# Expert steps at other ticks of a woven batch, and the second layer's weights on SyncE's queue

## The chip, the cores and the metric

One core of one Trainium2 chip runs the whole kernel. The metric is the device time of one execution in microseconds (us), as a median of several runs. TensorE is written PE, VectorE DVE, ScalarE ACT, GpSimd POOL and SyncE SP, as the profile writes them.

## The reference, cut to what matters

Two layers of the same form, x + attention(xn) * silu(ffn(xn)) with xn = layernorm(x), on x of shape (8, 256, 256), float32. In the first layer the feed-forward part is a mixture of 16 experts of which each row takes 4; in the second it is a dense one with quantised weights.

```python
x = L0_attn_x                                   # (8, 256, 256)
xn = _layernorm(x, axis=-1)
s = _L0_attn_ref(xn, L0_attn_Wq, L0_attn_Wk, L0_attn_Wv, L0_attn_Wo)   # 32 heads of 8, 8 key groups, causal
g = _silu(_L0_ffn_ref(xn, ...))                                         # experts
x = x + s * g
...
    logits = t @ gate_w.T + gate_b
    vals, idx = jax.lax.top_k(logits, TOP_K)                            # 4 of 16
    h = jnp.einsum('mh,eoh->emo', t, w1) + b1[:, None, :]               # first product, 256 -> 512
    a = jnp.minimum(h[..., ::2], LIMIT)
    b = jnp.clip(h[..., 1::2], -LIMIT, LIMIT)
    act = a * jax.nn.sigmoid(ALPHA * a) * (b + 1.0)
    y = jnp.einsum('emi,edi->emd', act, w2) + b2[:, None, :]            # second product, 256 -> 256
...
xn = _layernorm(x, axis=-1)
s = _L1_attn_ref(xn, ...)                                               # 16 heads of 16, causal
g = _silu(_L1_ffn_ref(xn, ...))     # (wq - 128) * scale as weights, 256 -> 704 -> 256
x = x + s * g
```

## The kernel before, in words

`layer0` sorts the 2048 rows by expert into 79 blocks of 128 rows, each block for one expert, and then walks over 8 batches (one batch is one of the 8 sequences of 256 rows). Batch 0 carries the sorting beside its attention. Batches 1 to 6 are one loop body (`batches`, a loop from 1 to 7) and carry 12 blocks each; batch 7 carries the last 7. `layer1` follows after a barrier.

Inside a batch each engine has its own program, and each program is two generators that `weave` interleaves by ticks: at each tick the attention gives one piece, and then the experts give as many pieces as the table `EXPERTS_AT` says for that tick. All five engines use the same table, so it sets the order of the work on every engine's queue. Engines run their queues in order; semaphores join them.

A batch has 70 ticks of attention. On PE they are: ticks 0 to 4, five fills of transposes for q and k (L593, L600); ticks 5 to 28, the **row pass**, 24 fills of scores (L613 to L618) in a ring of four banks, whose maxima DVE takes one by one (L1133); tick 29, the **turn of the maxima** (L624), which DVE copies (L1138, L1139) and SP sends with eight small DMAs into the tile `shift` (L326); ticks 30 to 61, twelve **key fills** (L668 to L676), six of each half of the heads, with ACT's exponentials (L852) and POOL's causal masks (L458) behind them; the **first context** (L632 to L638) at tick 47, after the seventh key fill, and the **second context** at tick 62, after all; then the **tail**: the next batch's xn turned (L562) at tick 63 and projected (L571) at 65, the context turned (L649) at 51, 55, 64 and 67, and the output product (L706) at 69. In the tail DVE normalises the context (L1108, L1110: the third quarter at 64, the last at 67), and rotates and stacks the next batch's q and k (`rotate` at 65 and 67, L1062 to L1071; `stack` at 66 and 68, L1078 to L1082).

A block k of the experts gives four pieces, named here by what PE does:

- **H**k, first product (L734, L736). DVE then takes the two halves from the bank (L1179, L1180) and ACT the tanh (L897), as parts of the same piece.
- **T**k, the activated rows turned (L744); ACT copies them out (L902).
- **R**k, the rows of block k turned (L717); ACT copies them (L887); POOL gathers the rows of block k+2 (L368, L371, L372). In the piece R(k+1) stands DVE's activation of block k (L1188, L1192), which T of block k waits for.
- **Y**k, second product (L754, L756); ACT copies it (L911) and SP stores it (L347).

The pieces come in the order R0, H0, R1, H1, T0, R2, Y0, H2, T1, R3, Y1, ... H11, T10, Y10, T11, Y11. Y waits for ACT's copy of T, and ACT's copy of T of one block stands in ACT's queue behind the tanh of the next block.

In batch 7, when POOL has given its last block's pieces, it runs `layer1_loads` in its queue between two key fills: it waits until all 79 blocks are stored, issues eight indirect DMAs for the second layer's first rows (L411) and six DMAs for its weights (L421), and only then goes on with the masks. After the batches POOL and DVE subtract 128 from the quantised weights (L500, L1219). In batch 7 DVE also works out the gates of all rows (L933 to L947) between the third and the last normalisation of the context.

```python
        for _ in range(steps.get(tick, 0) if attending else 1):
            beside = beside and next(other, "end") != "end"
```

## Time and profile before

| what | value |
|---|---|
| median of 3 runs | 1187.64 us (1186.84 to 1192.09) |
| the profiled execution, its own time | 1188.77 us |
| its span from first to last instruction | 1187.0 us |
| mean granted PE clock | 0.944 of full |
| PE busy | 970.6 us (82%) |
| PE's weight loads busy | 596.6 us (50%) |
| DVE busy | 668.3 us (56%) |
| ACT busy | 428.6 us (36%) |
| POOL busy | 317.2 us (27%) |

Busy time is that of one engine over the whole span; a matmul's end is modelled, and an engine can be busy and yet be waited for by nobody. Which wait counts is read from single stretches: the six batches of the loop stand from about 121 us to 675 us, batch 7 from there to 766 us, and the second layer from about 769 us to the end.

### The profile page before, as it was taken

What the parts mean: (1) busy time and instruction counts of PE and PEld (TensorE: products, weight loads), DVE (VectorE), ACT (ScalarE), POOL (GpSimd) and SP (SyncE); (2) the same over time, 40 slices, a digit from 0 to 9 for tenths busy, and PEclk for the clock granted to TensorE, in tenths of its full rate; (3) what the DMA queues carried; (4) which work ended last, traced back from release to release, by engine and by line L of the source; (5) the groups of instructions that cost most, each with busy time, mean ns of one, the idle gap of its engine ahead of it and who ended that gap; (6) DMA issues with size and microseconds to landing.
All of it is one profiled execution on the core that took longest, in us unless ns stands there. A gap on an engine that the chain in (4) does not pass through costs nothing. (4 is left out here: it accounts for less than half of the span.)

```text
span 1187.0 us, 18469 instructions
## 1 busy us (share of the span) xinstructions
PE 970.6 (82%) x5203; PEld 596.6 (50%) x5204; DVE 668.3 (56%) x1676; ACT 428.6 (36%) x854; POOL 317.2 (27%) x565
## 2 busy tenths in 40 slices
PE   1976888887888897797897886349989999899997
PEld 0633534543543553543553553126767667676675
DVE  7666734643652562571472480367677586676862
ACT  2343343343343334324325324014343443434333
POOL 5024333143233234224224216342121222112000
PEclk9966998999999999999999997569999999999999
DMA  8530110110110110110110113211111110101000
GB/s 298 199 144 1 47 45 28 45 41 22 44 46 27 44 37 27 49 41 27 44 41 31 40 33 104 77 52 33 31 27 32 40 32 31 32 27 44 19 10 10
DMA packets 35645, 59.32 MB, mean 50 GB/s; under 512 B 7072, under 2 KB 29728, under 8 KB 35104
## 3 DMA queue, kind: packets, MB, share of 16 engines
q0 software_dynamic: 7584, 21.96, 6.5%
q1 hardware_dynamic: 26400, 23.38, 6.0%
q10 hardware_dynamic: 1632, 13.63, 3.0%
q8 instruction: 14, 0.23, 0.1%
q14 instruction: 15, 0.12, 0.0%
HBM read 41.45 MB, written 16.91 MB: 49 GB/s over the span
## 5 line engine op out<-in xcount | busy, mean ns | idle before, releaser
L1179 DVE TENSOR_SCALAR expert_work<-bank 128x256 f32<-128x256 f32 x79 | 33.5, 424 | 266.5 <-PE bank L736 264.7
L736 PE MATMUL bank<-large,expert_work 128*128 x316 | 148.9, 594 | 0.0
L1133 DVE TENSOR_REDUCE nmax<-ring 128x2 f32<-128x512 f32 (+1 forms) x192 | 119.2, 682 | 4.2 <-PE ring L618 3.1
L852 ACT ACTIVATE shared<-ring 128x1024 f32<-128x1024 f32 x96 | 97.3, 1027 | 49.1 <-PE ring L676 27.2
L368 POOL COPY rows_no<-block_tokens 128x1 uint32 (+1 forms) x79 | 15.3, 194 | 309.2 <-PE bank L717 296.9
L897 ACT ACTIVATE expert_work<-expert_work 128x256 f32<-128x256 f32 x79 | 32.9, 417 | 177.9 <-DVE expert_work L1179 177.9
L1561 PE MATMUL bank<-xnT,large 128*128 128x256 f32 (+1 forms) x384 | 92.9, 381 | 0.0
L372 POOL DMA_INDIRECT rows_in<-normed_rows,rows_no x79 | 80.6, 1021 | 16.4 <-issue 9.7
L756 PE MATMUL bank<-w,expert_work 128*128 x316 | 84.0, 388 | 0.0
L458 POOL TENSOR_SCALAR_AFFINE_SELECT shared<-shared 128x512 f32<-128x512 f32 (+1 forms) x96 | 83.4, 886 | 0.0
L736 PEld LDWEIGHTS bank<-large,expert_work 128*128 128x128 f32 x316 | 57.8, 191 | 42.8 <-issue 39.1
L1561 PEld LDWEIGHTS bank<-xnT,large 128*128 128x128 f32 (+1 forms) x384 | 65.9, 182 | 12.7 <-issue 3.4
L911 ACT ACTIVATE expert_work<-bank 128x256 f32<-128x256 f32 x79 | 30.7, 389 | 111.1 <-PE bank L756 86.1
L1643 ACT ACTIVATE p<-ring 128x512 f32<-128x512 f32 x96 | 54.7, 596 | 35.6 <-PE ring L1511 26.2
L617 PE MATMUL ring<-kT,qT 128*128 128x512 f32 x128 | 67.0, 550 | 0.0
L1388 POOL TENSOR_TENSOR ready<-ready 128x1 f32<-128x1 f32 x56 | 12.0, 214 | 194.5 <-DVE nmax L1794 52.0
L1794 DVE TENSOR_REDUCE nmax<-ring 128x2 f32<-128x512 f32 (+1 forms) x96 | 60.2, 683 | 2.5 <-PE ring L1468 1.8
L1673 ACT ACTIVATE htanh<-bank,s_gate 128x256 f32<-128x256 f32 (+1 forms) x48 | 22.7, 474 | 107.8 <-PE bank L1561 107.6
L1390 POOL DMA_INDIRECT large<-expert_rows,rows_no x56 | 56.0, 999 | 9.5 <-issue 2.9
L453 POOL TENSOR_TENSOR ready<-carrier 128x1 f32<-128x1 f32 x64 | 14.3, 223 | 160.2 <-ACT shared L852 160.0
L756 PEld LDWEIGHTS bank<-w,expert_work 128*128 128x128 f32 x316 | 53.8, 190 | 5.1
L632 PE MATMUL ring<-shared,v 128*32 128x512 f32 x128 | 21.1, 735 | 39.1 <-POOL shared L458 39.1
(255 smaller groups left out, 2084.7 us busy)
## 6 DMA issues: line engine op xcount, KB each, us to landing
expert_rows<-expert_work SPq DMA_DIRECT2D x79, 128.0 KB, 1.7
large<-in_w ACTq DMA_DIRECT2D x2, 4096.0 KB, 20.2
w<-in_w ACTq DMA_DIRECT2D x2, 2048.0 KB, 10.3
attention_rows<-s_sb SPq DMA_DIRECT2D x9, 256.0 KB, 2.1
large<-attention_rows SPq DMA_DIRECT2D x9, 256.0 KB, 2.7
normed_rows<-w SPq DMA_DIRECT2D x8, 256.0 KB, 16.5
out_x<-dout SPq DMA_DIRECT2D x8, 256.0 KB, 2.2
shift<-nmaxT SPq DMA_DIRECT2D x96, 6.0 KB
```

The source lines that it names most:

```text
L372: nc.gpsimd.indirect_dma_start(rows_in[:, u, :], None, t_rows, bass.IndirectOffsetOnAxis(rows_no[:, u:u + 1], 0)).then_inc(gathered[u], 16)
L458: nc.gpsimd.affine_select(o, o, [[0, o.shape[1]], [1, P]], ALU.is_ge, 0.0, base=0, channel_multiplier=-1).then_inc(s["masked"], 1)
L617: pe.matmul(o[:], qT[:, hj, P:T], kT[:, hj // 4, 2 * u - 2:2 * u, :], start=True, stop=False)
L736: ins = pe.matmul(HB[:], rowsT[:, c * P:(c + 1) * P], w1[:, c, bass.ds(e * 2 * I, 2 * I)], start=False, stop=(c == KC - 1))
L756: ins = pe.matmul(YB[:, 0:D], actT[:, c * P:(c + 1) * P], w2[:, c, bass.ds(e * D, D)], start=False, stop=(c == KC - 1))
L852: act.activation(dst, PAIR[slot].rearrange("p (g n) -> p g n", g=2), ACT.Exp, scale=float(HD0) ** -0.5).then_inc(s["probs"], 1)
L1133: V.tensor_reduce(dst, src, AX.X, ALU.max, negate=True).then_inc(s["row_max"], 1)
L1179: V.tensor_scalar(gate, HB[:, 0:I], LIMIT, 0.5, ALU.min, ALU.mult).then_inc(s["gate_in"], 1)
L1390: nc.gpsimd.indirect_dma_start(rows[:, c, :], None, y_rows, bass.IndirectOffsetOnAxis(rows_no[:, c:c + 1], 0)).then_inc(s["rows_in1"], 16)
L1561: ins = pe.matmul(HIDDEN[c % 2][0:r, n * T:(n + 1) * T], w[:, k, c * P:c * P + r], xnT[:, k, :], start=(k == 0), stop=(k == KC - 1))
L1643: act.activation(dst.rearrange("p j q -> p (j q)"), S[f_ % 2][:], ACT.Exp, scale=float(HD1) ** -0.5).then_inc(s["probs1"], 1)
L1794: V.tensor_reduce(dst, src, AX.X, ALU.max, negate=True).then_inc(s["row_max1"], 1)
```

## The change

The table `EXPERTS_AT` is written anew: the same pieces in the same order, at other ticks. The six DMAs for the second layer's weights go from POOL's queue to SP's, behind the store of the last block, on a semaphore of their own (`layer1_weights`); the eight indirect DMAs for the first rows stay on POOL, but now stand after the last batch instead of inside it (`layer1_rows`). POOL's and DVE's conversions wait accordingly. SP waits for `y_stored` of all blocks before the weights.

```diff
-    EXPERTS_AT = {0: 1, 1: 1, 2: 1, 3: 1, 4: 2, 6: 1, 8: 1, 10: 1, 12: 1, 14: 1, 16: 1, 18: 1, 20: 1, 22: 1, 24: 1, 26: 1, 28: 1,
-                  29: 5, 31: 1, 33: 1, 35: 1, 37: 1, 39: 1, 41: 1, 43: 1, 45: 1, 48: 1, 51: 1, 54: 1, 57: 1,
...
+                  62: 2, 63: 2, 64: 2, 65: 2, 67: 2, 69: 2}
...
+                    if blocks == BLOCKS - (B - 2) * BPB:
+                        sp.wait_ge(s["y_stored"], 1 + 16 * BLOCKS)
+                        coming, full = layer1_data(m), HID // P
+                        columns = "(c p) n -> p c n"
+                        for dst, src in ((coming["raw_gate"], a["w_gate"].rearrange(columns, p=P)),
...
+                            sp.dma_start(dst, src).then_inc(s["layer1_weights"], 16)
+                        yield
...
-            def layer1_loads():
+            def layer1_rows():
...
-                    pool.dma_start(dst, src).then_inc(s["layer1_in"], 16)
...
-                    if last:
-                        layer1_loads()
-                        yield
-
...
-            pool.wait_ge(s["layer1_in"], 16 * (QT * TOPK + 6))
+            layer1_rows()
+            pool.wait_ge(s["layer1_in"], 16 * QT * TOPK)
+            pool.wait_ge(s["layer1_weights"], 16 * 6)
...
-            dve.wait_ge(s["layer1_in"], 16 * (QT * TOPK + 6))
+            dve.wait_ge(s["layer1_weights"], 16 * 6)
```

In words, by ticks, for a batch of the loop (line numbers of the changed kernel are 1 higher on PE, ACT and DVE, and 3 or 12 higher in POOL's part):

- ticks 0 to 28: the same 18 pieces; the k transposes at tick 4 now stand ahead of H1, and T0, R2 stand in the row pass instead of ahead of it; the last of them, T3 and R5, come at tick 25 (before at 26 and 28).
- tick 29: before Y3, H5, T4, R6, Y4 in one row; now Y3, H5, and T4, R6 after the first key fill, Y4 after the second.
- ticks 36 to 61: before Y5, H7, T6, R8, Y6 (37 to 45), H8, T7, R9, Y7 (48 to 57); now H6, T5, R7, Y5, H7, T6, R8 (36 to 45), Y6, H8, T7, R9, Y7, H9 (48 to 59).
- ticks 62 to 70: before H9 to Y11 with T8, R10, Y8, then T9, R11, Y9, then T10, Y10, then T11, Y11 (T8 and Y8 have one piece of attention between them, the other pairs none); now T8, R10 / Y8, H10 / T9, R11 / Y9, H11 / T10 / Y10, T11 / Y11, with one piece of attention at each stroke but the last.

PE's queue around the second context of a loop batch: the last key fill, Y7 (L754), the context (L632 to L638), H9 (L734) and the turn of xn (L562), T8 (L744) and R10 (L717) before,

```order
L671 MATMUL ring<-qT,kT 128x512 x2
L676 MATMUL ring<-shift,ones_at 128x512 x2
L754 MATMUL bank<-bias,pick 128x256
...
L632 MATMUL ring<-shared,v 32x512 x4
L635 MATMUL ring<-shared,v 32x512 x4
L638 MATMUL ring<-shared,v 32x512 x4
...
L734 MATMUL bank<-bias,pick 128x512
...
L562 MATMUL ring<-ident,xn 128x128 x4
L744 MATMUL bank<-ident,expert_work 128x128 x2
...
L717 MATMUL bank<-ident,rows_in 128x128 x2
```

and the same place of the changed kernel:

```order
L672 MATMUL ring<-qT,kT 128x512 x2
L677 MATMUL ring<-shift,ones_at 128x512 x2
L755 MATMUL bank<-bias,pick 128x256
...
L735 MATMUL bank<-bias,pick 128x512
...
L633 MATMUL ring<-shared,v 32x512 x4
L636 MATMUL ring<-shared,v 32x512 x4
L639 MATMUL ring<-shared,v 32x512 x4
L745 MATMUL bank<-ident,expert_work 128x128 x2
...
L718 MATMUL bank<-ident,rows_in 128x128 x2
...
L563 MATMUL ring<-ident,xn 128x128 x4
```

H9 has moved from behind the second context to ahead of it, and T8 and R10 ahead of the turn of xn.

POOL's queue ahead of that context: the masks of the eleventh key fill (two instructions), the gather that goes with R9, and the mask of the twelfth key fill, before,

```order
L458 AFFINE_SELECT shared<-shared 128x4x128 x2
...
L368 COPY rows_no<-block_tokens 128x1
...
L371 TENSOR_TENSOR carrier<-carrier 128x1
L372 DMA rows_in<-normed_rows,rows_no 128x256
...
L453 TENSOR_TENSOR ready<-carrier 128x1
L458 AFFINE_SELECT shared<-shared 128x1024
```

and now:

```order
L380 COPY rows_no<-block_tokens 128x1
...
L383 TENSOR_TENSOR carrier<-carrier 128x1
L384 DMA rows_in<-normed_rows,rows_no 128x256
...
L456 TENSOR_TENSOR ready<-carrier 128x1
L461 AFFINE_SELECT shared<-shared 128x4x128 x2
...
L461 AFFINE_SELECT shared<-shared 128x1024
```

The gather no longer stands between the two masks, but ahead of both.

DVE's queue in the tail, from the last instruction of the first `rotate`: before, the two takes of H10 (L1179, L1180), the first `stack`, the activation of block 10 (L1188, L1192) and the last normalisation (L1108, L1110),

```order
L1071 TENSOR_TENSOR shared<-shared 128x320
...
L1179 TENSOR_SCALAR expert_work<-bank 128x256
L1180 TENSOR_SCALAR expert_work<-bank 128x256
L1078 CAST shared<-shared 128x32x16
L1079 CAST shared<-shared 128x16x8
...
L1081 TENSOR_TENSOR shared<-shared 128x16x8
L1082 TENSOR_TENSOR shared<-shared 128x32x16
L1188 SCALAR_TENSOR_TENSOR expert_work<-expert_work 128x256
L1192 SCALAR_TENSOR_TENSOR expert_work<-expert_work 128x256
...
L1108 RECIPROCAL rec<-bank 128x16
...
L1110 TENSOR_TENSOR cx<-bank,rec 128x4x4x8
```

and now, where the two takes are those of H11:

```order
L1072 TENSOR_TENSOR shared<-shared 128x320
...
L1180 TENSOR_SCALAR expert_work<-bank 128x256
L1181 TENSOR_SCALAR expert_work<-bank 128x256
L1079 CAST shared<-shared 128x32x16
L1080 CAST shared<-shared 128x16x8
...
L1082 TENSOR_TENSOR shared<-shared 128x16x8
L1083 TENSOR_TENSOR shared<-shared 128x32x16
...
L1109 RECIPROCAL rec<-bank 128x16
...
L1111 TENSOR_TENSOR cx<-bank,rec 128x4x4x8
```

The takes of H11, which before came after the second `rotate`, now stand ahead of the first `stack` and of the last normalisation.

## Rows read from the trace of the kernel before

**Rows 1.** Windows, one loop batch: busy us, PEclk, DMA share, GB/s.

```profile
306.00:398.30 92.30, 77.52 (x370) 42.18 (x370) 44.77 (x104) 34.12 (x71) 28.36 (x56) 0.98 0.12 37
```

**Rows 2.** Groups by line, PE, 306 to 398.3: busy, mean ns | idle before <-releaser.

```profile
L754 PE MATMUL bank<-bias,pick 128*128 128x256 bf16 x12 | 3.4, 280 | 5.4 <-ACT expert_work L902 5.4
...
L613 PE MATMUL ring<-kT,qT 128*128 128x512 f32 x8 | 4.3, 533 | 1.4 <-DVE kT L1121 1.4
...
L632 PE MATMUL ring<-shared,v 128*32 128x512 f32 x16 | 2.1, 605 | 3.6 <-POOL shared L458 3.6
```

**Rows 3.** Windows, the first and the second context of that batch.

```profile
357.98:360.90 2.92, 2.78 (x26) 0.67 (x24) 0.00 (x0) 0.07 (x1) 0.72 (x1) 1.00 0.28 90
...
373.83:378.24 4.41, 4.41 (x24) 0.87 (x25) 0.00 (x0) 0.00 (x0) 0.00 (x0) 0.61 0.00 0
```

**Rows 4.** Timeline ahead of the second context: start, us, engine, line [idle before].

```profile
369.57 1.41 POOL L458 TENSOR_SCALAR_AFFINE_SELECT shared<-shared 128x512 f32<-128x512 f32 x2
370.93 0.18 POOL L368 COPY rows_no<-block_tokens 128x1 uint32 x1
...
372.68 1.09 POOL L458 TENSOR_SCALAR_AFFINE_SELECT shared<-shared 128x1024 f32<-128x1024 f32 x1
...
373.83 1.07 PE L632 MATMUL ring<-shared,v 128*32 128x512 f32 x8 [3.58 <-POOL shared L458]
```

**Rows 5.** Timeline in the tail: H11, T10 and Y10 with ACT's copy.

```profile
390.60 0.38 PE L734 MATMUL bank<-bias,pick 128*128 128x512 bf16 x1
...
392.53 0.38 PE L744 MATMUL bank<-ident,expert_work 128*128 128x128 f32 x2
...
394.05 0.37 ACT L902 ACTIVATE expert_work<-bank 128x256 f32<-128x256 f32 x1
...
394.47 0.28 PE L754 MATMUL bank<-bias,pick 128*128 128x256 bf16 x1 [1.56 <-ACT expert_work L902]
```

**Rows 6.** Groups by line, PE, the tail alone (378.24 to 399.5).

```profile
L754 PE MATMUL bank<-bias,pick 128*128 128x256 bf16 x4 | 1.1, 283 | 3.7 <-ACT expert_work L902 3.7
```

**Rows 7.** Timeline in batch 0, which has no expert blocks: maxima, shift DMAs, first key fill.

```profile
63.91 0.42 PE L624 MATMUL bank<-ident,nmax 128*32 128x128 f32 x2 [1.76 <-DVE nmax L1133]
...
65.06 5.14 SPq L326 DMA_DIRECT2D shift<-nmaxT  x8
...
67.76 0.79 PE L668 MATMUL ring<-qT,kT 32*128 32x512 f32 x2 [3.43 <-DMA shift<-nmaxT]
```

**Rows 8.** Timeline, DVE: an activation after the row pass; a stack and its follower.

```profile
338.31 0.41 DVE L1188 SCALAR_TENSOR_TENSOR expert_work<-expert_work 128x256 f32<-128x256 f32 x1
...
388.57 0.42 DVE L1078 CAST shared<-shared 128x512 fp32r<-128x512 f32 x1
...
390.19 0.42 DVE L1188 SCALAR_TENSOR_TENSOR expert_work<-expert_work 128x256 f32<-128x256 f32 x1
```

**Rows 9.** Timelines of batch 7: POOL, ACT and PE around its second context.

```profile
726.16 0.96 POOL L411 DMA_INDIRECT large<-expert_rows,slots  x1 [1.86 <-DMA expert_rows<-expert_work]
...
744.28 1.09 POOL L458 TENSOR_SCALAR_AFFINE_SELECT shared<-shared 128x1024 f32<-128x1024 f32 x1
...
735.36 1.02 ACT L852 ACTIVATE shared<-ring 128x1024 f32<-128x1024 f32 x1 [1.11 <-PE ring L676]
...
745.43 1.94 PE L632 MATMUL ring<-shared,v 128*32 128x512 f32 x8 [10.12 <-POOL shared L458]
...
761.60 3.78 PE L706 MATMUL bank<-w_o,cx 128*128 128x256 f32 x8 [7.83 <-DVE cx L1110]
```

**Rows 10.** Timelines where POOL and DVE meet, and POOL's conversion of weights.

```profile
367.29 1.09 POOL L458 TENSOR_SCALAR_AFFINE_SELECT shared<-shared 128x1024 f32<-128x1024 f32 x1
...
367.32 1.33 DVE L1192 SCALAR_TENSOR_TENSOR expert_work<-expert_work 128x256 f32<-128x256 f32 x1
...
95.66 8.63 POOL L458 TENSOR_SCALAR_AFFINE_SELECT shared<-shared 128x512 f32<-128x512 f32 x1
...
747.65 3.79 POOL L500 TENSOR_SCALAR large<-large 128x1408 f32<-128x1408 int32 x1 [2.28 <-DMA large<-in_wo]
```

More of the change, by code:

```diff
@@ L174, in layer0 @@
     HEAD_TICKS, TAIL_TICKS = 4, 8
-    EXPERTS_AT = {0: 1, 1: 1, 2: 1, 3: 1, 4: 2, 6: 1, 8: 1, 10: 1, 12: 1, 14: 1, 16: 1, 18: 1, 20: 1, 22: 1, 24: 1, 26: 1, 28: 1,
-                  29: 5, 31: 1, 33: 1, 35: 1, 37: 1, 39: 1, 41: 1, 43: 1, 45: 1, 48: 1, 51: 1, 54: 1, 57: 1,
-                  62: 1, 63: 2, 64: 1, 65: 1, 66: 3, 67: 1, 68: 3, 69: 2}
+    EXPERTS_AT = {0: 1, 1: 1, 2: 1, 4: 1, 7: 2, 9: 1, 11: 1, 13: 2, 15: 1, 17: 1, 19: 2, 21: 1, 23: 1, 25: 2,
+                  29: 2, 31: 2, 33: 1, 36: 1, 39: 2, 42: 1, 43: 1, 45: 2, 48: 1, 50: 1, 53: 2, 56: 1, 59: 1,
+                  62: 2, 63: 2, 64: 2, 65: 2, 67: 2, 69: 2}
     ROUTE_AT = {0: 1, 1: 1, 2: 2, 3: 2, 4: 1, 6: 1, 8: 1, 10: 1, 33: 1, 40: 1, 45: 1, 46: 1, 56: 1, 61: 1, 65: 1, 70: 1}
@@ L190, in layer0 @@
         s = sems(nc, ctx, ["consts_in", "experts_in", "parts", "set", "bias_steps", "gate_steps", "exp_in", "exp_out",
-                           "experts_known", "gathered_even", "gathered_odd", "layer1_in", "blocks_known",
+                           "experts_known", "gathered_even", "gathered_odd", "layer1_in", "layer1_weights", "blocks_known",
                            "cleared", "ones_set", "shaped", "scaled", "vec", "weighted", "t_made", "stored_even", "stored_odd",
@@ L348, in experts @@
                             yield
+                    if blocks == BLOCKS - (B - 2) * BPB:
[3 more added lines that the diff above has]
+                        for dst, src in ((coming["raw_gate"], a["w_gate"].rearrange(columns, p=P)),
+                                         (coming["raw_up"], a["w_up"].rearrange(columns, p=P)),
+                                         (coming["raw_down"][:, 0:full, :], a["w_down"][0:full * P, :].rearrange(columns, p=P)),
+                                         (coming["raw_down"][0:ROWS[-1], full, :], a["w_down"][full * P:, :]),
+                                         (coming["w_qkv"], a["wqkv1"].rearrange(columns, p=P)),
+                                         (coming["w_o"], a["wo1"].rearrange(columns, p=P))):
+                            sp.dma_start(dst, src).then_inc(s["layer1_weights"], 16)
+                        yield
                 if blocks:
@@ L412, in layer1_loads @@
                                                 bass.IndirectOffsetOnAxis(m["slots"][:, i, k:k + 1], 0)).then_inc(s["layer1_in"], 16)
-                full = HID // P
-                columns = "(c p) n -> p c n"
-                for dst, src in ((coming["raw_gate"], a["w_gate"].rearrange(columns, p=P)),
-                                 (coming["raw_up"], a["w_up"].rearrange(columns, p=P)),
-                                 (coming["raw_down"][:, 0:full, :], a["w_down"][0:full * P, :].rearrange(columns, p=P)),
-                                 (coming["raw_down"][0:ROWS[-1], full, :], a["w_down"][full * P:, :]),
-                                 (coming["w_qkv"], a["wqkv1"].rearrange(columns, p=P)),
-                                 (coming["w_o"], a["wo1"].rearrange(columns, p=P))):
-                    pool.dma_start(dst, src).then_inc(s["layer1_in"], 16)
             coming = layer1_data(m)
```

## The prediction, as it was put on record

> **What bounds the kernel now.** I read the windows by batch first, then PE's groups inside one loop batch, then the timeline at the places where PE waits. The six loop batches are copies of each other, 92.3 us each, and make up almost half of the span. In one of them PE is busy 77.5 us, DVE 44.8, ACT 34.1, POOL 28.4, and the DMA engines 12% [rows 1]. So PE is the bound, and what can be won is the 14.8 us in which it is not busy, plus what it does at a low clock. The reader should look for who ends PE's idle time: 5.4 us before Y, ended by ACT's copy of the turned rows; 3.6 us before a context, ended by a mask of POOL; 1.4 us before the first fill of the row pass, ended by DVE's copy of k [rows 2]. These three are 10.4 of the 14.8.
>
> The 3.6 us are one wait, at the second context [rows 4]. Behind it that context takes 4.41 us at a granted clock of 0.61, where the first one takes 2.92 us at 1.00 [rows 3]: PE had waited, and part of what followed ran at 1.2 instead of 2.4 GHz. In batch 7 the same place waits 10.12 us, since POOL issues DMAs there first [rows 9].
>
> **The change part by part, per loop batch.** No instruction is added to or taken from a loop batch; only waits can change.
>
> *Second context.* Two things move. H9 now stands ahead of it: from the start of an H to what follows is 1.93 us (390.60 to 392.53) [rows 5]. And the gather of R9, which stood between POOL's last masks and held the last one from 370.93 to 372.68, 1.75 us, is now ahead of both [rows 4], in a stretch where POOL waits for ACT. Together 3.68 us against a wait of 3.58. If only H9 helped, 1.65 would be left; I take 0.2 left, so +3.4 (bounds +1.9 and +3.6). The exponential of the last key fill and its mask remain as a chain, so I do not take more.
>
> *Clock.* Without that wait the context should take the time of the first: 4.41 - 2.92 = +1.5 [rows 3] (bounds 0, if another wait does the same, and +1.5).
>
> *Key part, from the turn of the maxima to the first context.* Of the 5.4 us before Y, 3.7 lie in the tail [rows 2, 6], so 1.7 lie here; the table puts key fills between turn and product. But ACT's copy of a turn now stands behind an exponential of 1.02 us [rows 9] that itself waits for a key fill; for Y4 and Y5 I charge half of one each, 1.0 in all. A new wait comes at the first key fill. It needs the DMAs into `shift`; in batch 0, with nothing in between, 3.85 us pass from the turn of the maxima (63.91) to that fill (67.76), and there PE's idle time is put down to this DMA [rows 7]. Before, Y3, H5, T4, R6 and Y4 covered that. Now it is Y3 and H5 alone: 1.93 for H, about 1.1 for Y (an estimate: half as many columns as H), 0.2 for the turn itself (half of its 0.42 is passed before the next can start, an estimate), 3.2 in all. So 0.6 us of shift wait. Sum 1.7 - 1.0 - 0.6 = +0.1 (bounds -0.9, if Y waits as much as before and the shift wait comes on top by 0.9, and +1.7). Behind the first key fill PE holds T4 and R6, so POOL's gather is late by the same; POOL is idle there. SP's store of Y3 still goes out behind the eight DMAs, 5.14 us [rows 7], as before.
>
> *Start and row pass.* With the k turn ahead of H1, the copies of k are made under H1's 1.93 us [rows 5], so the 1.4 us at the first fill goes [rows 2]. But DVE takes 24 maxima there, and two activations that lay outside now lie between them: that of block 1, which came ahead of the first maximum, and that of block 4, which came after the last one, at 338.31 [rows 8]. Each is two instructions of 0.41, in all 1.7 us. PE ends the row pass by waiting for the last maximum. DVE can use some of the earlier start, and what it did after the last maximum (0.8) no longer holds the copy of the maxima; I take +0.3 (bounds -0.3, all 1.7 on the path, and +1.4).
>
> *Tail.* The 3.7 us before four Ys [rows 6] should mostly go, since attention work now lies between T and Y: the pattern before is T10 at 392.53, ACT's copy only at 394.05 (the tanh of the next block comes first in its queue), Y10 at 394.47 [rows 5]. But three new ones come. T8 now follows the context directly, and ACT first empties the context (1.0 us, taken as the exponential of the same size [rows 9]): about 0.8 before Y8. T11 now comes straight behind Y10 and waits until ACT has copied that one: about 0.7, and as much again before Y11. And the output product waits for the last normalisation, which on DVE now stands behind the takes of H11 and a whole `stack`, 1.62 us (388.57 to 390.19) [rows 8]. From the end of H11, DVE needs two takes of 0.4 (each as one instruction of rows 8), the stack's 1.6, and a normalisation, about 0.7 with the time to see H11's end (an estimate: two small instructions): 3.1. PE has T10 and a turn of twice its width to do, 0.6 (an estimate from T10's 0.38 [rows 5], part of which overlaps). So 2.4 to 2.5 us of wait in place of none. New waits 0.8 + 1.4 + 2.4 = 4.6 against 3.7; I take -0.7, since ACT's copies are counted a little late each (bounds -2.5 and +1.5). Queued behind the output product are Y10, T11, Y11; nobody but PE itself and the next batch waits for these.
>
> Sum per loop batch: 3.4 + 1.5 + 0.1 + 0.3 - 0.7 = +4.6 us. Six batches: 27.6 us.
>
> **Batch 7.** Its second context starts at 745.43, when POOL's last mask is made (744.28 plus 1.09); ACT's last exponential ends at 736.38 [rows 9]. POOL's queue was full of DMA issues from 726.16 on. With the weights on SP and the rows behind the masks, the last mask can follow its exponential: 736.4 plus 1.1, and the context at about 737.7: +7.7 us. The weights start as soon as before, and are needed only after the gates. The eight gathers come behind the masks, and then the conversion of the weights, 3.79 us [rows 10], which in the trace lay where DVE waited for PE.
>
> Now it falls on DVE's gates, for whose end the output product waits (7.83 us of idle [rows 9]). Does it hold DVE up? One pair of rows says yes: an activation issued at 367.32, 0.03 us after a mask on POOL had begun, took 1.33 instead of 0.42 us, and ended about when the mask did [rows 10]. Another says that POOL can be the one that is held: a mask that elsewhere takes half of 1.41 [rows 4] took 8.63 beside an unbroken run of DVE work in batch 0 [rows 10]. Cost between 0 and 3.8. DVE's gates wait for each other, which leaves gaps for POOL to start in, so I take the whole 3.8. Net +3.9 (bounds +3.9 and +7.7). The Trainium skill, "SBUF — State Buffer", section "Who interferes with whom", gives the same as a rule: "Issue order, not op shape, decides who blocks", and the second one waits out the whole instruction, if DVE reads two inputs from SBUF or uses both port pairs. By that rule the gates stop for the conversion once; the 1.33 us row agrees with it, and the net is 3.9.
>
> **The sum.** 27.6 + 3.9 = 31.5 us from the profiled execution's 1188.77 gives 1157.3. That execution lies 1.1 above the median of the runs, so on the median's scale 1156.
>
> **The rivals.** (a) *The tail takes more than I give it*: the output product's wait and the chain Y10, T11, Y11 come near their bound, 1.8 us more a batch. For it: DVE's queue now stands still for H11 with a finished `rotate` behind it. Against: PE has no other user of DVE there. 4.6 - 1.8 = 2.8 a batch: 16.8 + 3.9, about 1167. (b) *The low clock stays*, since the new wait at the output product (2.4) is nearly as long as the one that went (3.58). Against: it is a third shorter, and the tail's waits of up to 1.56 [rows 5] drew no dip: the batch's clock of 0.98 [rows 1] is 1.8 us lost in 92.3, and the second context alone, 0.39 of 4.41, accounts for 1.7 of it. 3.1 a batch: 18.6 + 3.9, about 1165. (c) *The conversion does not touch DVE*: 3.8 less, about 1152. (d) *The change moves waits and removes none*: the chains over ACT and DVE set a batch's length, and PE waits elsewhere; only batch 7 gains: 1187.6 - 3.9, about 1184, within 0.5%. Against: PE's order alone made the waits of 3.58 and 5.4. (e) *Slower*: place, the output product; the wait brings PE to half clock, and, with the short waits for row copies at the next batch's start, it stays there. At half clock every us costs about half (1.5 of 4.41 [rows 3], of which some was at full). It eats the 4.6 us from about 10 us of half clock a batch on; at 15 us the loss is 2.9 a batch, 17.4 - 3.9, about 1201. Against: one short dip a batch is all that a longer wait caused.
>
> **How the numbers follow.** My sum, with (c) as its upper end, 0.60; (a) 0.13; (b) 0.13; (d) 0.08; (e) 0.06. The likeliest is 1156. For the range: gains of 2.5 to 7 us a batch (the bounds of the terms do not all fall on one side) and 3.9 to 7.7 at the end give 1169 to 1138. That takes in (a), (b) and (c) and leaves (d) and (e) out. Half a per cent, 5.9 us, is about what a measurement here can tell from no change. Faster by more: 0.86; within: 0.08; slower: 0.06.
>
> **What would show it.** Right: a batch of about 87.7 us; no wait over 0.5 us before the second context, which takes 2.9 us at clock 1.00; a wait of 2 to 2.5 us before the output product, ended by DVE's normalisation; some 0.6 us before the first key fill, ended by the shift DMA; batch 7's context at its last mask, 8 us sooner after the last exponential, and one DVE instruction of the gates that takes about 4 us. Wrong: a batch still near 92 us with PE idle 14 us, or granted clocks below 0.9 in the tail.

## The result and the profile after

| | before | after |
|---|---|---|
| median of the runs taken side by side | 1189.87 us (1186.84 to 1196.65) | 1146.53 us (1146.46 to 1148.28) |
| ratio, with its 95% interval | | 0.963 (0.959 to 0.968) |
| span of the profiled execution | 1187.0 | 1144.8 |
| mean granted clock | 0.944 | 0.942 |
| loop batches 1 to 6, store of `s_sb` to store of `s_sb` | 553.8 | 516.6 |
| batch 7, the same way | 91.0 | 86.0 |

The kernel is 3.7% faster, 43 us by the medians and 42.2 by the spans. The forecast was a gain of 31.5 us, 1156 us, with a range of 1138 to 1169. Cut at the stores, the spans divide the gain into 37.2 us in the loop (forecast 27.6) and 5.0 in batch 7 (forecast 3.9); of the rest, the part ahead of the loop is 0.6 shorter and the part behind batch 7 is 0.5 longer, which adds up to 0.1.

These cuts favour the loop, since the new table leaves T11 and Y11 of a batch behind its store. PE's first fill of batch 7 shows it, before and after; the stores ahead of it stand at 675.08 and 637.32:

```profile
676.29 0.60 PE L593 MATMUL ring<-ident,shared 128*128 128x128 f32 x4
```

```profile
640.00 0.60 PE L594 MATMUL ring<-ident,shared 128*128 128x128 f32 x4
```

From the first fill of batch 1 (121.69 and 121.12) to that of batch 7 the gain is 35.7 us, or 5.95 a batch, and from there to the store of batch 7 it is 6.5.

The first view of after is the window over one loop batch, with three shorter stretches: us, busy us (instructions) of PE, PEld, DVE, ACT and POOL, granted clock, DMA share, GB/s.

```profile
292.05:377.85 85.80, 76.64 (x371) 42.22 (x370) 43.72 (x104) 34.44 (x70) 28.93 (x56) 0.98 0.13 40
...
326.00:330.00 4.00, 4.00 (x9) 1.73 (x9) 0.28 (x2) 0.38 (x1) 0.00 (x0) 0.63 0.02 7
358.00:360.75 2.75, 2.74 (x25) 0.70 (x25) 0.76 (x2) 0.42 (x1) 0.00 (x0) 1.00 0.00 1
...
202.00:206.00 4.00, 4.00 (x13) 2.71 (x11) 3.22 (x10) 0.60 (x1) 0.00 (x0) 0.58 0.00 0
```

Beside [rows 1] the work is the same and the time without PE work is 9.2 us instead of 14.8. The third row is the second context: 2.75 us at full clock, where [rows 3] had 4.41 at 0.61. The clock of the batch is 0.98 as before, though, and the other two rows show where it is now at its lower level, 1.2 GHz, for most of the stretch: about 0.7 us behind the turn of the maxima (PE had waited 2.30 us, at 324.81 it went on), and in batch 1 behind the start of the output product (which had waited 2.40).

The groups of PE by line in that batch answer to [rows 2]: busy us, mean ns | idle just before, and what ended it.

```profile
L735 PE MATMUL bank<-bias,pick 128*128 128x512 bf16 x12 | 4.9, 405 | 1.3 <-ACT expert_work L888 0.8 <-issue 0.4
L745 PE MATMUL bank<-ident,expert_work 128*128 128x128 f32 x24 | 4.8, 283 | 0.6 <-ACT expert_work L912 0.6
...
L614 PE MATMUL ring<-kT,qT 128*128 128x512 f32 x8 | 4.2, 520 | 0.0
...
L755 PE MATMUL bank<-bias,pick 128*128 128x256 bf16 x12 | 3.3, 278 | 1.4 <-ACT expert_work L903 1.4
...
L633 PE MATMUL ring<-shared,v 128*32 128x512 f32 x16 | 2.1, 604 | 0.0
...
L707 PE MATMUL bank<-w_o,cx 128*128 128x256 f32 x8 | 2.0, 392 | 2.4 <-DVE cx L1111 2.4
...
L625 PE MATMUL bank<-ident,nmax 128*32 128x128 f32 x2 | 0.4, 278 | 2.3 <-DVE nmax L1134 2.3
```

The three waits of [rows 2] are 5.4, 1.4 and 3.6 before, and 1.4, 0 and 0 now. Two have grown: the output product waits 2.4, and the turn of the maxima 2.3. The same two groups before:

```profile
L706 PE MATMUL bank<-w_o,cx 128*128 128x256 f32 x8 | 1.9, 379 | 0.0
...
L624 PE MATMUL bank<-ident,nmax 128*32 128x128 f32 x2 | 0.4, 278 | 1.3 <-DVE nmax L1133 1.3
```

The timeline of the tail shows the new wait at the output product as the prediction had added it up: start us, us, engine, line [idle before].

```profile
371.96 0.42 DVE L1180 TENSOR_SCALAR expert_work<-bank 128x256 f32<-128x256 f32 x1 [2.59 <-PE bank L737]
...
372.63 0.42 DVE L1079 CAST shared<-shared 128x512 fp32r<-128x512 f32 x1
...
373.53 0.69 DVE L1083 TENSOR_TENSOR shared<-shared 128x512 fp32r<-128x512 f32 x1
374.34 0.26 DVE L1109 RECIPROCAL rec<-bank 128x16 f32<-128x16 f32 x1
374.63 0.29 DVE L1111 TENSOR_TENSOR cx<-bank,rec 128x128 f32<-128x128 f32 x1
...
374.98 1.99 PE L707 MATMUL bank<-w_o,cx 128*128 128x256 f32 x8 [2.40 <-DVE cx L1111]
```

PE ends H11 at about 371.9. DVE takes it, does a stack from 372.63 to 374.22, then normalises, and PE stands still for all of it but T10 and the last context turn.

In batch 7, the timeline of POOL's conversion and DVE's gates:

```profile
712.08 0.42 DVE L947 TENSOR_TENSOR expert_work<-expert_work 128x256 f32<-128x256 f32 x1
712.48 3.78 POOL L501 TENSOR_SCALAR large<-large 128x1408 f32<-128x1408 int32 x1 [1.91 <-DMA large<-expert_rows,slots]
712.53 0.42 DVE L948 TENSOR_REDUCE gates<-expert_work 128x16 f32<-128x256 f32 x1
712.99 2.89 DVE L946 TENSOR_TENSOR expert_work<-row_of,row_list 128x256 f32<-128x256 f32 x1
...
718.84 3.78 PE L707 MATMUL bank<-w_o,cx 128*128 128x256 f32 x8 [9.84 <-DVE cx L1111]
```

L948, which reduces one input, starts 0.05 us after POOL's conversion and takes its usual 0.42. L946, which has two inputs, starts next and takes 2.89 where its other runs take 0.43; it ends when POOL is nearly done. The output product waits 9.84 us instead of the 7.83 of [rows 9].

### The profile page after: what moved, and what is told of

Read it like the earlier page. It is cut to its first block and busy times, and to the rows that moved or that the text cites. A ratio compares the mean times of both kernels' runs of the same rounds, so it can differ in the third digit from the quotient of the medians.

```text
span 1144.8 us, 18470 instructions
## 1 busy us (share of the span) xinstructions
PE 968.1 (85%) x5203; PEld 599.3 (52%) x5204; DVE 664.7 (58%) x1676; ACT 430.4 (38%) x854; POOL 316.4 (28%) x559
## 5 line engine op out<-in xcount | busy, mean ns | idle before, releaser
L1180 DVE TENSOR_SCALAR expert_work<-bank 128x256 f32<-128x256 f32 x79 | 33.6, 425 | 232.9 <-PE bank L737 232.9
L737 PE MATMUL bank<-large,expert_work 128*128 x316 | 154.1, 611 | 0.0
L757 PE MATMUL bank<-w,expert_work 128*128 x316 | 88.9, 406 | 0.0
L384 POOL DMA_INDIRECT rows_in<-normed_rows,rows_no x79 | 83.9, 1062 | 17.0 <-issue 11.9
L737 PEld LDWEIGHTS bank<-large,expert_work 128*128 128x128 f32 x316 | 60.1, 199 | 48.6 <-issue 41.7
L618 PE MATMUL ring<-kT,qT 128*128 128x512 f32 x128 | 70.8, 587 | 0.0
L757 PEld LDWEIGHTS bank<-w,expert_work 128*128 128x128 f32 x316 | 57.0, 201 | 7.8 <-issue 2.2
L1574 PE MATMUL bank<-large,hid 128*128 128x256 f32 (+1 forms) x192 | 48.8, 383 | 0.0
## 6 DMA issues: line engine op xcount, KB each, us to landing
large<-in_w ACTq DMA_DIRECT2D x2, 4096.0 KB, 19.6
```

Source lines behind the costliest of these rows:

```text
L384: nc.gpsimd.indirect_dma_start(rows_in[:, u, :], None, t_rows, bass.IndirectOffsetOnAxis(rows_no[:, u:u + 1], 0)).then_inc(gathered[u], 16)
L618: pe.matmul(o[:], qT[:, hj, P:T], kT[:, hj // 4, 2 * u - 2:2 * u, :], start=True, stop=False)
L737: ins = pe.matmul(HB[:], rowsT[:, c * P:(c + 1) * P], w1[:, c, bass.ds(e * 2 * I, 2 * I)], start=False, stop=(c == KC - 1))
L757: ins = pe.matmul(YB[:, 0:D], actT[:, c * P:(c + 1) * P], w2[:, c, bass.ds(e * D, D)], start=False, stop=(c == KC - 1))
L1574: ins = pe.matmul(DOWN[:, i * D:(i + 1) * D], hid[0:r, d_ % 2, i * P:(i + 1) * P], w_down[0:r, d_, :], start=(d_ == 0 and i == 0), stop=(d ...
```

## The experiments

The theory going in: a batch is as long as PE's work plus PE's waits, so the gain is the sum of the waits that went, less those that came. The rivals are that the clock, not the waits, decides; that what PE wins in one place it loses in another; and, for batch 7, that the conversion is not what stretches the gate instruction. Each kernel was timed beside the kernel before on the same chip (medians of before in the three groups: 1190.62, 1190.85 and 1191.75 us). Batch 0, which no edit touches, takes 120.7 to 125.1 us up to its store in the thirteen traces, 44 to 58 us of that at the lower clock. So a difference of one to three us between two kernels is read here from the batches of the traces, and not from the medians alone. In the cuts from the table below, the lines are broken so that the place that changes stands out.

"A dip" below is a stretch of the granted clock at its lower level, found with windows of 1 us over the loop batches; almost all are of one length, and one that lasts twice as long counts as two. The kernel before has seven, two of these (one stretch of double length) in batch 1 and one in each later batch; after has eight: five behind the turn of the maxima, three behind the output product.

**e1_table: the table alone.** The edit is the change's first hunk, the table, and nothing else: the second layer's rows and weights stay on POOL's queue in batch 7.

> The new table alone; the second layer's rows and weights are loaded from POOL inside batch 7, as before. Path theory (a batch is as long as PE's work plus PE's waits, and each wait that the table removes comes straight off): the loop batches are those of the changed kernel, 86.4 us a batch and 84.5 for the first, 37 us less in all; batch 7 keeps its wait of about 10 us at the second context and stays near 91. About 1151 to 1153 us. Rival (the table's gain needs the loads out of POOL's queue, or the end takes back what the loop gives): 1160 or more. Rival (the table is worth what was forecast, 4.6 us a batch): about 1160.

Measured: 1154.94 us, ratio 0.970 (0.968 to 0.972). The loop takes 517.2 us, as in after. Batch 7 takes 92.2 against 91.0 before: its wait at the second context is still 10.78 us, and it begins with the T11 and Y11 that the new table leaves behind the store; from its first fill on it is 1.1 us shorter. So the whole loop gain is the table's, and it is more than was forecast. The loop has eight dips, as after has, but four at each of the two places.

**e2_move: the move alone.** The edit is after with the old table.

> The old table with the weights on SP's queue and the rows behind the masks. Path theory: the loop batches stay at 92.3; batch 7's second context comes some 8 us sooner, and one gate instruction of DVE is stretched by 2 to 4 us by POOL's conversion; net 4 to 6 us, about 1182 to 1184. Rival (the conversion does not meet the gates here): 8 us, about 1180. Rival (the output product waits for DVE's gates whatever the context does): within 1 us of before, about 1187.

Measured: 1186.56 us, ratio 0.997 (0.995 to 0.999). The loop batches stay at 92.2, batch 7 takes 85.0 instead of 91.0: 6.0 us. The medians show 4 us, and the spans 3.2: in this trace batch 0 is 3.1 us longer than in that of before. The groups of batch 7 on PE, and then DVE's and POOL's timeline:

```profile
L707 PE MATMUL bank<-w_o,cx 128*128 128x256 f32 x8 | 3.8, 654 | 10.7 <-DVE cx L1111 10.7
...
L633 PE MATMUL ring<-shared,v 128*32 128x512 f32 x16 | 3.0, 833 | 2.9 <-POOL shared L461 2.9
```

```profile
752.11 3.78 POOL L501 TENSOR_SCALAR large<-large 128x1408 f32<-128x1408 int32 x1 [1.83 <-DMA large<-expert_rows,slots]
...
752.20 3.31 DVE L946 TENSOR_TENSOR expert_work<-row_of,row_list 128x256 f32<-128x256 f32 x1
```

The waits at the two contexts fall from 10.6 us in all to 2.9, and the output product's grows by 2.9, as much as the one gate instruction is stretched (3.31 instead of 0.42).

**e3_h9: one piece of the old table moved.**

```diff
-                  29: 5, 31: 1, 33: 1, 35: 1, 37: 1, 39: 1, 41: 1, 43: 1, 45: 1, 48: 1, 51: 1, 54: 1, 57: 1,
-                  62: 1, 63: 2, 64: 1, 65: 1, 66: 3, 67: 1, 68: 3, 69: 2}
+                  29: 5, 31: 1, 33: 1, 35: 1, 37: 1, 39: 1, 41: 1, 43: 1, 45: 1, 48: 1, 51: 1, 54: 1, 57: 1,
+                  59: 1, 63: 2, 64: 1, 65: 1, 66: 3, 67: 1, 68: 3, 69: 2}
```

> The kernel before with one piece moved: H9 at tick 59, ahead of the second context, instead of tick 62. Path theory: 1.93 us of work cover as much of the wait of 3.58, which becomes 1.65; 1.9 us in each of six batches, 11.6 us, about 1176. If the low clock behind that wait goes with it, 1.5 us a batch more, about 1167. Rival (what PE wins at the context it loses in the tail, where T8, R10, Y8 now follow one another without H9): within 3 us of before, about 1187.

Measured: 1171.01 us, ratio 0.982 (0.980 to 0.985), 19.6 us for one number of the table. The wait at the second context, and the windows of three batches:

```profile
368.30 1.07 PE L632 MATMUL ring<-shared,v 128*32 128x512 f32 x8 [1.65 <-POOL shared L458]
```

```profile
300.59:389.23 88.64, 76.07 (x370) 42.05 (x370) 44.87 (x104) 34.06 (x71) 28.12 (x56) 1.00 0.12 39
389.23:477.96 88.73, 76.06 (x370) 42.04 (x370) 44.87 (x104) 34.06 (x71) 28.12 (x56) 1.00 0.12 39
566.49:656.78 90.29, 77.74 (x370) 42.62 (x370) 44.86 (x104) 34.07 (x71) 28.11 (x56) 0.98 0.12 38
```

The wait is 1.65, as worked out. The batch falls from 92.3 to 88.7, of which 1.9 is that wait, 0.4 a Y that no longer waits, and the rest (1.3) about the clock: five of six batches have no dip at all, and the one that has is 1.6 us longer. Its dip stands ahead of the second context, behind a wait of 1.14 us at a key fill that the other five batches have too. The rival that the tail takes it back is out. Here the prediction's clock term (1.5 a batch) is nearly right.

**e4_r9: another piece of the old table moved.**

```diff
-                  29: 5, 31: 1, 33: 1, 35: 1, 37: 1, 39: 1, 41: 1, 43: 1, 45: 1, 48: 1, 51: 1, 54: 1, 57: 1,
+                  29: 5, 31: 1, 33: 1, 35: 1, 37: 1, 39: 1, 41: 1, 43: 1, 45: 1, 48: 1, 51: 2, 57: 1,
```

> The kernel before with one piece moved: R9 at tick 51, so that its gather on POOL stands ahead of the masks of the last two key fills instead of between them. Path theory: the last mask follows its exponential, the wait of 3.58 becomes 1.83; 1.75 us in each of six batches, 10.5 us, about 1177; with the low clock gone as well about 1168. Rival (the gather was hidden, the last mask waits for its exponential): no change, about 1187. Rival (the gather in its new place waits for PE's turn and holds earlier masks): slower, 1190 or more.

Measured: 1189.92 us, ratio 0.999 (0.997 to 1.000): nothing. The wait did shrink, from 3.58 to 2.37 us:

```profile
371.00 0.20 POOL L453 TENSOR_TENSOR ready<-carrier 128x1 f32<-128x1 f32 x1
371.14 1.22 POOL L458 TENSOR_SCALAR_AFFINE_SELECT shared<-shared 128x512 f32<-128x512 f32 x2
...
372.46 1.08 POOL L458 TENSOR_SCALAR_AFFINE_SELECT shared<-shared 128x1024 f32<-128x1024 f32 x1
373.60 0.20 PEld L632 LDWEIGHTS ring<-shared,v 128*32 128x32 f32 x8 [2.77 <-POOL shared L458]
373.60 1.93 PE L632 MATMUL ring<-shared,v 128*32 128x512 f32 x8 [2.37 <-POOL shared L458]
```

The gather now holds the pair of masks ahead of the last one for part of its 1.75 us, so 1.2 of the 1.75 was won. But the trace has ten dips in the loop instead of seven, up to three of them in one batch. Six waits shorter by 1.2 are 7.2 us; three more dips at 1.6 us (what one cost in e3) are 4.8, which leaves 2.4, and the loop of the profiled execution is shorter by that: 551.4 against 553.8. None of the theories had more dips in it. Three of the ten stand ahead of the second context, behind no wait longer than 1.14 us, and the batches of before have the same waits there without a dip.

**e5_h11: after, with H11 later.**

```diff
-                  62: 2, 63: 2, 64: 2, 65: 2, 67: 2, 69: 2}
+                  62: 2, 63: 2, 64: 2, 65: 1, 67: 2, 69: 2}
```

(H11 follows the attention's piece of tick 67 and T10 comes right behind it.)

> The changed kernel with H11 two ticks later (tick 67, behind the last normalisation in DVE's queue and behind the last context turn in PE's) instead of tick 65. Path theory: the output product's wait of 2.40 us, which DVE's takes of H11 and its stack caused, goes, and no other comes, since T11 has the output product and Y10 ahead of it: 2.4 us in each of six batches, 14.4 us, and the dips of the clock that followed that wait (three in the trace) go with it, up to 5 us: 1127 to 1132 us. Rival (the chain from H11 over takes, tanh and activation to T11 and Y11 now ends the batch): most of the 2.4 comes back as a wait before T11, 1142 or more.

Measured: 1127.85 us, ratio 0.948 (0.945 to 0.950), 18.7 us below after. PE's groups in a batch:

```profile
L745 PE MATMUL bank<-ident,expert_work 128*128 128x128 f32 x24 | 4.9, 284 | 0.8 <-DVE expert_work L1193 0.8
L669 PE MATMUL ring<-qT,kT 32*128 32x512 f32 x16 | 4.0, 497 | 1.5 <-ACT shared L853 1.1 <-DMA shift<-nmaxT 0.4
...
L707 PE MATMUL bank<-w_o,cx 128*128 128x256 f32 x8 | 1.9, 379 | 0.0
```

The output product's wait is gone, and the wait of T11 is 0.8 (now for the activation) instead of 0.65. Only three dips are left, all behind the turn of the maxima. With one the batch takes 83.84 us, without 82.9. A dip there costs 0.9, not 1.6, in part because in the batches without it the first key fill waits 0.4 us for the shift DMAs, which the slower H5 otherwise covers. Batch 7 is 0.9 us longer than in after (86.9 against 86.0).

**e6_r5: after, with R5 later.**

```diff
-    EXPERTS_AT = {0: 1, 1: 1, 2: 1, 4: 1, 7: 2, 9: 1, 11: 1, 13: 2, 15: 1, 17: 1, 19: 2, 21: 1, 23: 1, 25: 2,
-                  29: 2, 31: 2, 33: 1, 36: 1, 39: 2, 42: 1, 43: 1, 45: 2, 48: 1, 50: 1, 53: 2, 56: 1, 59: 1,
+    EXPERTS_AT = {0: 1, 1: 1, 2: 1, 4: 1, 7: 2, 9: 1, 11: 1, 13: 2, 15: 1, 17: 1, 19: 2, 21: 1, 23: 1, 25: 1,
+                  29: 3, 31: 2, 33: 1, 36: 1, 39: 2, 42: 1, 43: 1, 45: 2, 48: 1, 50: 1, 53: 2, 56: 1, 59: 1,
```

> The changed kernel with R5, and so DVE's activation of block 4, at tick 29 instead of 25: it leaves the row pass, where DVE's maxima are what PE waits for. Path theory: the wait at the turn of the maxima falls from 2.30 by two instructions of 0.42, to about 1.45; 0.85 us in each of seven batches, 6 us, and if a wait of 1.3 draws no low clock, as in the kernel before, up to five dips of 1.65 us go with it, 8 us: 1132 to 1141 us. Rival (DVE has slack in the row pass and only the last maximum counts): no change, 1145 to 1148. Rival (R5's gather on POOL and T4 come late instead): a new wait at T4 or H7, no gain.

Measured: 1142.31 us, ratio 0.960 (0.956 to 0.963), 4.2 us below after. The groups of a batch:

```profile
L669 PE MATMUL ring<-qT,kT 32*128 32x512 f32 x16 | 4.0, 497 | 2.1 <-ACT shared L853 1.1 <-DMA shift<-nmaxT 0.9
...
L625 PE MATMUL bank<-ident,nmax 128*32 128x128 f32 x2 | 0.4, 278 | 1.7 <-DVE nmax L1134 1.7
```

The wait at the turn fell by 0.6, not 0.85, and 0.9 us of wait for the shift DMAs came in its place. By waits this edit gives nothing; what it gained are the five dips behind the turn, none of which is left (three behind the output product are). The loop is 6.4 us shorter by that; batch 7 takes 88.7 us instead of 86.0, with 34 us of it at the lower clock instead of 29.

**e7_conv: after, with the gate weights converted on DVE.**

```diff
-            nc.gpsimd.tensor_scalar(coming["w_gate"], coming["raw_gate"], -128.0, None, ALU.add)
...
-            for dst, src in ((coming["w_up"], coming["raw_up"]),
+            for dst, src in ((coming["w_gate"], coming["raw_gate"]), (coming["w_up"], coming["raw_up"]),
```

> The changed kernel with the conversion of the gate weights (3.78 us on POOL) moved to DVE, behind its other two conversions' first. Theory (POOL's conversion holds one instruction of DVE's gates, 2.89 instead of 0.43 us, and the output product of batch 7 waits for the gates): all gate instructions are 0.43, the output product's wait falls from 9.84 by 2.5 to about 7.4, and since DVE's own conversion is some 0.6 us and lies beside the output product, the time falls by 2.0 to 2.5 us, to about 1144. Rival (the gate instruction is stretched by something else, the row gathers or the weights' transfers): it stays at 2.9 us, and the time at 1146 to 1147.

Measured: 1144.37 us, ratio 0.961 (0.959 to 0.963), 2.2 us below after. All gate instructions take 0.42 or 0.43 us; one of those that the conversion could have held, from DVE's timeline, and the output product among the groups of batch 7:

```profile
712.63 0.42 DVE L945 TENSOR_TENSOR expert_work<-row_of,row_list 128x256 f32<-128x256 f32 x1
```


```profile
L706 PE MATMUL bank<-w_o,cx 128*128 128x256 f32 x8 | 3.8, 654 | 7.5 <-DVE cx L1110 7.5
```

The wait is 2.3 us shorter, with the eight row gathers and the weights' transfers where they were, and batch 7 takes 83.6 us instead of 86.0. (The intervals of the two ratios overlap; it is the trace that decides.) So it was the conversion that held DVE.

**e8_all: the edits of e5, e6 and e7 together.**

> The three edits together: H11 at tick 67, R5 at tick 29, the conversion on DVE. If each wait comes straight off the path: 14.4 + 6 + 2.3 = 22.7 us less than the changed kernel, about 1124, and with all dips of the low clock in the loop gone (eight of 1.65) down to 1111. Rival (the waits return elsewhere): 1135 or more.

Measured: 1122.57 us, ratio 0.943 (0.940 to 0.945). Its loop takes 497.2 us, that of e5 497.5: as e6 showed, R5's move is worth nothing in waits, and both have three dips. What it has over e5 comes from batch 7, 80.4 us against 86.9: about 2.8 is the output product's wait (7.84 us instead of 10.63), and much of the rest goes with the clock, which is at its lower level for 13 us of this batch instead of 27. The three dips stand elsewhere than in e5: one behind the first key fill, and two at the start of batches 2 and 3, where PE had waited three times, 0.3, 0.8 and 0.5 us. From PE's timeline, and the window behind it:

```profile
207.02 0.44 PE L744 MATMUL bank<-ident,expert_work 128*128 128x128 f32 x2 [0.80 <-DVE expert_work L1192]
```

```profile
208.00:209.00 1.00, 1.00 (x3) 0.85 (x4) 0.00 (x0) 0.00 (x0) 0.00 (x0) 0.50 0.13 41
```

**e9_r9_back: after, with R9's gather between the masks again.**

```diff
-                  29: 2, 31: 2, 33: 1, 36: 1, 39: 2, 42: 1, 43: 1, 45: 2, 48: 1, 50: 1, 53: 2, 56: 1, 59: 1,
+                  29: 2, 31: 2, 33: 1, 36: 1, 39: 2, 42: 1, 43: 1, 45: 2, 48: 1, 50: 1, 53: 1, 54: 1, 56: 1, 59: 1,
```

> The changed kernel with R9 alone at tick 54 instead of 53, so that its gather stands between POOL's masks of the last two key fills again, as before the change; H9 stays ahead of the second context. Theory (the first term of the prediction: H9 covers 1.93 us and the gather's move 1.75, and the wait of 3.58 needed both): the second context waits 1.6 to 1.8 us again; 1.7 in each of six batches, 10 us, about 1156 to 1157, with one or two dips of the clock more or fewer. Rival (H9 alone covers the wait in the new order, since the masks come earlier relative to PE): wait below 0.5 us, 1146 to 1149.

Measured: 1160.92 us, ratio 0.974 (0.971 to 0.977), 14.4 us above after. The wait at the second context, and the windows of a batch:

```profile
364.50 1.06 PE L633 MATMUL ring<-shared,v 128*32 128x512 f32 x8 [1.15 <-POOL shared L461]
```

```profile
297.44:385.94 88.50, 78.24 (x371) 43.50 (x370) 44.36 (x104) 34.41 (x70) 28.56 (x56) 0.96 0.13 39
...
362.00:372.00 10.00, 8.45 (x48) 3.64 (x47) 1.60 (x4) 2.87 (x6) 3.77 (x7) 1.00 0.16 52
381.50:385.50 4.00, 4.00 (x12) 3.02 (x13) 3.58 (x11) 0.33 (x1) 0.00 (x0) 0.57 0.00 0
```

The wait came back at 1.15, less than forecast, since the last masks come earlier relative to PE than in the old table. The context itself runs at full clock. But the dip behind the output product, in three batches of six in after, is now in all six, and the loop has eleven dips. The loop is 11.8 us longer: 6.9 are the six waits, the rest goes with three more dips.

**e10_cover: e8 with PE work moved into the waits.** The cut is against after; from tick 65 on, and in the conversion, the kernel is e8.

```diff
-    EXPERTS_AT = {0: 1, 1: 1, 2: 1, 4: 1, 7: 2, 9: 1, 11: 1, 13: 2, 15: 1, 17: 1, 19: 2, 21: 1, 23: 1, 25: 1, 29: 3, 31: 2,
+    EXPERTS_AT = {0: 1, 1: 1, 2: 1, 4: 1, 7: 2, 9: 1, 11: 1, 13: 2, 15: 1, 17: 1, 19: 2, 21: 1, 23: 1, 28: 1, 29: 5,
```

> The three edits of the run before, and two more moves: T3 at tick 28 (it stands in the wait for the last maximum), and T4, R6 at tick 29 ahead of the first key fill (they stand in the wait for the shift DMAs). Path theory: the wait at the turn of the maxima falls from 1.72 by T3's 0.4 to 1.3, the one at the first key fill from 0.9 by T4's and R6's 0.6 to 0.3; 1.0 us in each of seven batches, 7 us less than the 1122.6 of the three edits: about 1115 to 1117. Rival (T4 then waits for block 4's activation, or Y3 for T3's copy, as long as it saves): 1121 to 1124.

Measured: 1117.97 us (1114.50 to 1118.16), ratio 0.937 (0.934 to 0.940), the fastest of all: 28.6 us below after. A batch, and PE's groups in it:

```profile
365.63:447.70 82.07, 75.28 (x371) 41.76 (x370) 43.76 (x105) 34.39 (x70) 29.18 (x56) 1.00 0.13 42
```

```profile
L667 PE MATMUL ring<-qT,kT 32*128 32x512 f32 x16 | 3.9, 484 | 1.6 <-ACT shared L851 1.1 <-DMA shift<-nmaxT 0.5
...
L623 PE MATMUL bank<-ident,nmax 128*32 128x128 f32 x2 | 0.4, 278 | 1.5 <-DVE nmax L1132 1.5
```

The loop has no dip left. The waits shrank less than worked out (1.54 for 1.3 at the turn, 0.4 to 0.9 by batch for 0.3 at the first key fill); together 0.65 a batch by the means over the loop, 3.9 us in six. The loop is 6.9 us shorter than that of e8 (490.3); the rest goes with the three dips. The waits at the batch's start that two dips of e8 follow are here too (0.3, 0.8 and 0.5 us), and draw none.

**e11_start: after, with the old places up to tick 28.**

```diff
-    EXPERTS_AT = {0: 1, 1: 1, 2: 1, 4: 1, 7: 2, 9: 1, 11: 1, 13: 2, 15: 1, 17: 1, 19: 2, 21: 1, 23: 1, 25: 2,
+    EXPERTS_AT = {0: 1, 1: 1, 2: 1, 3: 1, 4: 2, 6: 1, 8: 1, 10: 1, 12: 1, 14: 1, 16: 1, 18: 1, 20: 1, 22: 1, 24: 1, 26: 1, 28: 1,
```

> The changed kernel with the old places for ticks 0 to 28 (H1 ahead of the k transposes, T3 at 26, R5 at 28), the new ones from 29 on. It measures the prediction's term for the start and the row pass (+0.3 us a batch). By the waits of the two traces: 1.42 at the first fill of the row pass and 0.4 more before H come back, 1.03 at the turn of the maxima goes, 0.8 a batch or 5.6 us in seven, about 1152; by the forecast's term 0.3 a batch, about 1149. With the shorter wait at the turn the low clock behind it may go (five dips), but the wait for the shift DMAs, which it hid, then shows: from 2 to 4 us less, 1146 to 1150. Rival (the new start is where the change's gain beyond the forecast came from, over 2 us a batch): 1160 or more.

Measured: 1148.93 us, ratio 0.963 (0.961 to 0.966). The median is 2.4 us above that of after, but the ratio is the same, and so is the loop, 516.6 us in both; batch 7 is 0.3 us longer, batch 0 is 3.6 us longer and the part behind batch 7 1.5 us shorter. PE's groups in a batch:

```profile
L614 PE MATMUL ring<-kT,qT 128*128 128x512 f32 x8 | 4.3, 534 | 1.4 <-DVE kT L1122 1.4
...
L625 PE MATMUL bank<-ident,nmax 128*32 128x128 f32 x2 | 0.4, 278 | 1.3 <-DVE nmax L1134 1.3
```

The waits came back as read, but with two dips in the loop instead of eight, both behind the output product. So the new start saves 0.8 us of waits a batch, and in these traces all of it is paid for with dips.

## Why the prediction was right, and where its sizes were off

Per loop batch of after the traces give a gain of 5.8 us (92.3 to 86.4, the mean of batches 2 to 6) against 4.6 forecast. That the total fell into the range is in part luck: one term of five failed, and several waits that were charged too dearly made up for it and more. By the prediction's terms:

- **Second context, +3.4 forecast: right.** Measured 3.6, no wait is left. That it takes both moves is shown: H9 alone leaves 1.65 (e3), the gather's move alone 2.37 (e4), and taking the gather's move out of after brings 1.15 back (e9).
- **Clock, +1.5 forecast: this step failed, measured about 0.** The second context itself does what was said, 2.75 us at full clock, and shortening that wait alone to 1.65 does bring the full clock in five batches of six (e3). But the prediction took the place for the cause, and only its lower bound allowed for another wait that does the same. Behind the new waits of 2.3 at the turn and 2.4 at the output product the lower clock comes back: eight dips in the loop instead of seven. Rival (b) named the output product for it and was right there three times in six; nobody had named the turn of the maxima, where it came five times in six. e5 and e6, which shorten one of these waits each, each lose the dips behind theirs, and e10, which shortens both, has none. e8 shortens both too and still has three, elsewhere, so these two waits are not the only places for a dip.
- **Key part, +0.1 forecast: mis-sized, about +1.2.** The old waits of 1.7 are down to 0.25 at Y4 and at Y5, where 0.5 each was charged. The 0.6 us of shift wait is right as a mechanism (0.35 in after's batch without a dip behind the turn, and 0.4 in e5's) but it shows only there; in the other five the slow H5 hides it. This term is read from the waits; no run takes that part of the table by itself.
- **Start and row pass, +0.3 forecast: +0.8 in waits, about 0 in time.** The wait at the row pass is gone (1.4), 0.4 more at H, and the turn waits 1.0 longer, so +0.8 of waits, as e11 shows from the other side; in time the loops of e11 and after do not differ, since dips follow the longer wait at the turn.
- **Tail, -0.7 forecast: about -0.2.** The output product's 2.4 was right to the tenth and with the chain that was named (takes of H11, stack, normalisation); Y8 waits 0.40 instead of 0.8, T11 0.65 and Y11 0.48 instead of 0.7 each. e5 shows that this wait was avoidable.

These are 3.6 + 1.2 + 0.8 - 0.2 = 5.4 from waits and about nothing from the clock. PE's idle time, added up over the batch, fell by 5.6; some 0.2 to 0.4 of the 5.8 are not put down to any place. Batch 1 gained 8.0 by the stores, but 5.6 from its first fill to that of batch 2 (93.3 to 87.7): the rest is work that now stands behind its store and counts in batch 2.

Batch 7: the wait at contexts fell by 8.2 (7.7 forecast), the output product waits 2.0 longer (3.8 forecast): 6.2 against 3.9, of the 6.5 that the batch gains from its first fill on. The mis-sized term is the conversion, taken whole at 3.8. It holds one gate instruction, as forecast, but only for what is left of it when the first gate instruction with two inputs starts (2.0 to 2.9 us of wait, here and in e2). The Trainium skill, "SBUF — State Buffer", section "Who interferes with whom", tells these apart: an instruction of DVE with two inputs in SBUF contends with a GpSimd instruction that reads SBUF, a reduction never does on this chip. The trace agrees: L948, the reduction, runs its 0.42 us beside the conversion, and L946 ends at 715.88, the conversion at 716.26.

Of the rivals, (d) and (e) are out, and (a) was the wrong way round: the tail took less. (b) had the mechanism, and its 1165 us missed because the other terms gave more. (c) is out by e7.

## What to carry to other kernels

When PE is the bound and its order is written by hand, read who ends each of its waits and move a piece of PE work that has its inputs ready in front of it; one number of a table, moved alone, was worth 20 us (e3), where the whole change is worth 43. After such a move look first at the waits that it makes, and whose instructions now stand in front of the one that PE waits for: here two takes and a stack of DVE ahead of the last normalisation gave back 2.4 us a batch, and moving H11 by two ticks returned 18.7 us in all. A low granted clock behind a wait that goes can come back behind another wait that stays or grows, so a gain for it is no safe term of a sum while waits of such a length are left; the runs show a few dips behind shorter ones too (e3, e4, e8), and a loop without any only in e10.

## What the runs showed of the hardware that was not expected

- The lower clock does not always follow the same wait. In after, the wait of 2.40 us at the output product is the same in all six loop batches, and three of them have a dip behind it. With 1.15 us of wait more at the second context, some 16 us ahead of the output product (e9), all six have it. The order of the loop's work is the same in after, e1 and e7; each has eight dips, but five and three, or four and four, at the two places, and in other batches. Why it is three of six and not all or none stays open.
- What a dip costs depends on what stands behind it: 1.6 us where nothing else would have been waited for (e3), 0.9 where the slower work in part covered a wait for a DMA that came anyway (e5).
- The runs of one and the same kernel differ along with the mean clock: of the runs of before in the first group, the one with a span of 1184.9 us has 0.945, one with 1191.2 us has 0.937. The loop's dips need not be all of it: batch 0 takes 120.7 us with 44 at the lower clock in after, and 125.1 with 58 in e8, though its work is the same. The runs of e10 spread over 3.7 us; the one that was traced has no dip in its loop.
